# Three small constant loads issued by SyncE's queue in place of ScalarE's

**Profiler page.** How to read it: one execution, slowest core, us unless ns; L and a number is a source line. 1 busy time by engine, 2 the same in 40 slices (tenths; PEclk the granted TensorE clock), 3 DMA queues, 4 the chain that set the end, 5 groups by cost and what they waited for, 6 DMA issues and landing times.

```text
span 694.8 us, 16901 instructions
## 1 busy us (share of the span) xinstructions
PE 676.0 (97%) x6607; PEld 642.2 (92%) x6607; DVE 506.9 (73%) x1165; ACT 306.9 (44%) x679; POOL 236.4 (34%) x295
## 2 busy tenths in 40 slices
PE   8999999999999999999999999999999999999994
PEld 6878899999999999989999989999999999999994
DVE  6978877888988889878878765766657574747561
ACT  4554554545445454454544334444434342525230
POOL 5664010120401204011030362654545355453513
PEclk9999999999999999999999999999999999999998
DMA  8931000000000000000000412444354444343202
GB/s 253 279 95 30 2 1 18 7 17 15 19 17 4 18 17 19 18 3 17 18 19 19 127 54 93 107 104 116 82 141 90 106 103 92 99 86 97 30 8 22
DMA packets 33531, 42.82 MB, mean 62 GB/s; under 512 B 7522, under 2 KB 27124, under 8 KB 33467
## 3 DMA queue, kind: packets, MB, share of 16 engines
q1 hardware_dynamic: 20171, 27.85, 13.0%
q0 software_dynamic: 11120, 11.44, 9.4%
q10 hardware_dynamic: 2176, 2.64, 1.3%
HBM read 32.76 MB, written 10.25 MB: 62 GB/s over the span
## 4 chain that ended last, share of the span: by engine, by line
PE 76%; DVE 13%; issue 3%; SPq 2%; ACT 2%; DMA 1%; POOL 0%; POOLq 0%; ACTq 0%; DVEq 0%
PE pair L1563 12%; PE pair L1564 11%; PE pair L1565 11%; PE lone L1563 8%; PE lone L1565 7%; PE lone L1564 7%; PE pair L1681 4%; PE ct_ps L1691 4%; PE vt_ps L1668 3%; PE lone L1910 2%; PE pair L1734 2%; DVE vals L1163 2%; DVE zsum L1153 2%; DVE top L1144 2%; SPq L444 2%
## 5 line engine op out<-in xcount | busy, mean ns | idle before, releaser
L799 POOL DMA_INDIRECT out<-yrow,held x48 | 75.5, 1572 | 99.7 <-DVE yrow L1524 91.5
L1563 PE MATMUL pair<-xe_hi,fc_hi 128*128 128x384 f32 (+1 forms) x256 | 82.6, 323 | 0.8 <-issue 0.6
L1564 PE MATMUL pair<-xe_lo,fc_hi 128*128 128x384 f32 (+1 forms) x256 | 82.4, 322 | 0.0
L1565 PE MATMUL pair<-xe_hi,fc_lo 128*128 128x384 f32 (+1 forms) x256 | 82.3, 322 | 0.0
L1030 ACT ACTIVATE act_f<-pair 128x384 f32<-128x384 f32 (+1 forms) x120 | 48.7, 455 | 73.1 <-PE pair L1565 61.0
L863 ACT ACTIVATE expo<-expo 69x552 f32<-69x552 f32 x64 | 42.5, 664 | 56.3 <-DVE expo L1147 55.5
L778 POOL DMA_INDIRECT held<-token_rows,found_ix x48 | 54.3, 1132 | 33.4 <-issue 12.2
L849 ACT ACTIVATE qkv<-lone,bq_sb 128x276 f32<-128x276 f32 x95 | 46.1, 485 | 36.4 <-PE lone L1565 36.1
L849 ACT ACTIVATE qkv<-pair,bq_sb 128x276 f32<-128x276 f32 x97 | 47.1, 485 | 33.4 <-PE pair L1565 32.9
L1563 PE MATMUL pair<-xT_hi,wq_hi 128*128 128x276 f32 x194 | 59.9, 309 | 0.0
L1563 PE MATMUL lone<-xT_hi,wq_hi 128*128 128x276 f32 x190 | 58.5, 308 | 0.4 <-DVE z_row L1090 0.4
(11 more groups left out here) (269 smaller groups left out, 2003.5 us busy)
## 6 DMA issues: line engine op xcount, KB each, us to landing
raw_fc<-c_fc SPq DMA_DIRECT2D x8, 1024.0 KB, 5.8
raw_pj<-c_proj SPq DMA_DIRECT2D x8, 1024.0 KB, 5.9
raw<-w_qkv SPq DMA_DIRECT2D x6, 512.0 KB, 9.9
out<-h SPq DMA_DIRECT2D x8, 276.0 KB
token_rows<-sent POOLq DMA_DIRECT2D x7, 285.7 KB, 7.0
raw<-patches SPq DMA_DIRECT2D x3, 384.0 KB, 5.0
raw<-patches ACTq DMA_DIRECT2D x3, 384.0 KB, 7.2
raw<-w_l ACTq DMA_DIRECT2D x1, 1024.0 KB, 7.7
```

Source lines behind the costliest of these rows:

```text
L799: pool.indirect_dma_start(out, bass.IndirectOffsetOnAxis(ap=xg[p][0:n, t, D:D + 1].bitcast(U32), axis=0), yrow[p][0:n, t, :], None, bounds ...
L1563: pe.matmul(dst, l_hi, r_hi, start=(first and n == 0), stop=False)
L1564: pe.matmul(dst, l_hi, r_lo, start=False, stop=False)
L1565: done = pe.matmul(dst, l_lo, r_hi, start=False, stop=(last and n == len(terms) - 1))
```

**Timings so far.**

- median of 3 runs: 695.81 us (695.8 to 696.43)
- span of the profiled execution: 694.8 us
- busy TensorE / VectorE / ScalarE / GpSimd: 676.0 / 506.9 / 306.9 / 236.4 us
- granted clock of TensorE, 37 to 41, 41 to 45, 45 to 49 us: 1.00, 0.57, 1.00
- TensorE busy in 70 to 100 us: 28.83 of 30 us
- VectorE busy in 61 to 70 us: 8.86 of 9 us

**Task.**

```python
patches = patchify(x)                                  # 32*36 rows of 768
z = layernorm(layernorm(patches, g1, b1) @ W_proj + b_proj, g2, b2)
h = concat([cls, z], 1) + pos_emb
h = concat([h, txt], 1)                                # 32 x 69 x 256
a = layernorm(h)
q, k, v = a @ q_w + q_b, a @ k_w + k_b, a @ v_w + v_b  # 16 heads of 64
h = h + softmax(q @ k.T / 8) @ v @ l_w.T + l_b
t = layernorm(h)
logits = t @ w_g                                       # top 2 of 8 experts, capacity, 256 -> 1024 -> 256
h = h + moe(t, logits, c_fc, c_proj)
```

**Change tried.** The three loads leave ScalarE's program and stand in SyncE's, behind the last text loads and ahead of the row moves of tile 5. Semaphores and waits are the same.

```diff
             move_rows(4)
             for run in TEXT_RUNS[2:]:
                 load_text(run, slice(1, GROUPS), s_texts)
+            sp.dma_start(bq_sb[:, :], b_qkv).then_inc(s_const, 16)
+            sp.dma_start(bl_sb[:, :], b_l).then_inc(s_const, 16)
+            sp.dma_start(wg_sb[:, :, :], w_g.rearrange("(k p) n -> p k n", p=128)).then_inc(s_const, 16)
             for i in range(5, PT - 1):
                 move_rows(i)
             sp.dma_start(parts_of[:, :, :], id_parts).then_inc(s_parts, 16)
...
                 if NOW < i <= 6:
                     high_wq(i - 1)
-                if i == 5:
-                    act.dma_start(bq_sb[:, :], b_qkv).then_inc(s_const, 16)
-                    act.dma_start(bl_sb[:, :], b_l).then_inc(s_const, 16)
-                    act.dma_start(wg_sb[:, :, :], w_g.rearrange("(k p) n -> p k n", p=128)).then_inc(s_const, 16)
                 if i == 4:
```

**Outcome.** The edit cost 0.73% of the run time.

The changed kernel takes 701.34 us (median of six runs, 699.09 to 705.32) where the kernel before took 696.04 (six runs, 695.4 to 698.11): 5.3 us more by the medians. The ratio is 1.0073, 95% interval 1.0053 to 1.0092, which is 5.1 us. One execution out of ten of the first kernel under the experiments took 923.01 us at a granted clock of 0.653, a slow state that the ratio there leaves out.

What follows compares the result with a forecast made beforehand. It took ScalarE's wait for the constants to delay the first scores, with TensorE full behind them to the end; +3.1 us later scores and +0.4 us lower clock gave +3.5 us, so 699.3 us, 696.7 to 702.0 eight times in ten.

Steps and rivals of the forecast that it cites:

- The constants land at about 55 us, behind the text loads: In SyncE's queue: if it keeps its order, the three loads land after the text, seen landed at 54.5 us.
- The scores start 3.1 us later: At TensorE's first scores: they start 0.9 us after the constants land, at 55.9 us instead of 52.79.
- TensorE may come out at a lower clock, an estimated 0.4 us: Ahead of the scores: TensorE idles some 5 us and may then run at a lower clock, costing 0.4 us.
- The rest of the patch stage starts about 1.4 us earlier: Before attention: without the three issues, ScalarE's idle 1.47 us goes and later patch work starts about 1.4 us earlier.
- The granted clock of 0.57 behind the issues, from which the forecast hoped for more: In the patch stage: the 4 us behind ScalarE's idle time ran at clock 0.57, so perhaps over 1.4 us gained.
- The rival forecast of 694.4 us: Small loads overtake the text, land by 51 us, patch stage keeps 1.4 us; faster by over 0.2% was given 0.10.
- Behind the scores the shift is kept: After the scores: VectorE is nearly full and TensorE full to the end, so the 3.1 us delay stays.
- The row moves behind, 2.4 us later, cost nothing: In SyncE's queue behind the new issues: row moves come 2.4 us later, but their rows are wanted some 30 us on.

Runs made afterwards that it cites:

- the first kernel under the experiments: The changed kernel with the three loads put ahead of the last three text loads in SyncE's queue: 696.27 us, ratio 1.0006 to the kernel before.

**Why the prediction was right, and where its steps were not.**

The main cause is ScalarE's wait for the three constants ahead of its first projection copy. In the changed kernel it stood idle 6.46 us there, with its release by the landing of the gate weights. The same three loads issued a second time by SyncE at the same place, with ScalarE's own loads kept and nothing waiting on the new ones, left the time at 696.26 us (696.07 before); the loads issued by SyncE early enough to have landed left it at 696.27. So all of the loss of 5.1 to 5.3 us hangs on that wait: some 3.5 us are the scores' later start, some 1.6 to 1.8 us the lower clock that TensorE has behind its own idle time.

- **"The constants land at about 55 us, behind the text loads": right in time, incomplete in mechanism.** The profiled execution lost 2.86 us before the change acts; with that taken off they land at 55.2. But they do not wait for the text as a whole. Of the three text loads issued ahead of them, that of 23 rows runs through one lane of the queue (one of 16 DMA engines), piece by piece at 24 GB/s, and only the part of each constant that goes through that lane is late: 45 of 48 increments were there 3.57 us before the next one. With that load put behind the constants the kernel took 696.81 us; with the larger one of 32 rows put behind instead it took 701.53 us.
- The Trainium skill, "DMA: Bandwidth & Descriptors", section "Why a DMA increments its semaphore by 16 and not by 1", says that the number of engines that a hardware-generated DMA uses is the largest one up to 16 that divides the slowest dimension, size-1 dimensions left out, of both its source and its destination. By that rule 23 partitions go through one engine, 32 and 128 through sixteen. These traces agree: a floor of 24 GB/s while the 23-row load runs, and one increment in sixteen late for each constant.
- **"The scores start 3.1 us later": the size was 3.4 to 3.5.** The changed kernel shows 3.4 with the slow start taken off. The changed kernel with 28 spare matmuls in TensorE's idle time begins its scores at 55.55 us, the kernel before with the loads issued twice at 52.03, 3.52 apart.
- **"TensorE may come out at a lower clock, an estimated 0.4 us": the term that was mis-sized.** The 0.4 was worked out from no row, and the idle time ahead of the scores was 3.43 us, not some 5. The cost is 1.8 us by the trace: 4.69 us from the scores to the first exponential instead of 2.85, with a granted clock of 0.60 from 57 to 61 us. With 28 spare matmuls in the idle time the clock stayed at 1.00, the stretch took 2.86 us, and the kernel 699.7 us against 701.34. This term makes 1.4 of the 2.0 us by which the time came out above the 699.3 forecast; the scores' start makes another 0.3.
- **"The rest of the patch stage starts about 1.4 us earlier": wrong.** With the loads in SyncE's queue ahead of the text, so that ScalarE neither issues nor waits, the kernel took 696.27 us. ScalarE's patch copy did begin 1.43 us earlier, and VectorE used it no earlier, 40.01 against 39.88 us: it was busy with norms ahead of it in its own order, and GpSimd's row scales behind came no sooner. ScalarE's 1.47 us lay in VectorE's shadow. The granted clock of 0.57 behind the issues, from which the forecast hoped for more, does not go with them: it was 1.00 where ScalarE issued the three loads just the same and SyncE repeated them. The sum did not need this step. The rival forecast of 694.4 us did, in which the loads land in time and the patch stage's gain is kept, and the kernel that had just these conditions took 696.27.
- **"Behind the scores the shift is kept": right.** From the fourth exponential to the last one both kernels need the same 323.0 us.
- **"The row moves behind, 2.4 us later, cost nothing": right, though the delay was smaller.** In the changed kernel they begin 1.7 us later. The kernel before with the loads issued twice began them at 49.27 us against 48.07, though its text loads were issued 0.5 us earlier, and took 696.26 us.

Unsettled is why executions of the changed kernel spread over 699.09 to 705.32 us: the profiled one lost 2.86 us before the change acts, in a part where both programs are alike. Its granted clock was 0.50 from 10.0 to 13.4 us, where the kernel before had 1.00; whether that is the cause is not shown.

**What to carry to other kernels.**

An issue that blocks an engine is worth moving only if somebody takes up that engine's result sooner; look in the timeline at the consumer, not at the idle time. A small load takes its place behind what the queue still has in each single lane, so before moving it look for large loads with an awkward number of partitions (here 23) ahead of it, and for its first reader's time. And count a stall of TensorE at more than its length: here 3.5 us of delay brought 1.8 us of slower clock with them.

**What the runs showed of the hardware that was not expected.**

- Landing times of loads that share a semaphore mislead. On the shared semaphore the bias load showed 2.6 us and the gate weights 5.8; on its own, in the same place, the bias load showed 6.6. The view counts the first 16 increments as the first load's, whichever load they came from.
- The length of an issue depends on the queue's state, not only on the load. The gate weights' issue took 1.61 us on ScalarE's queue behind a 1 MB load and 0.43 us on SyncE's. Behind the 23-row text load the next issue was held instead. In the changed kernel's chain of work (below) the 32-row load took 3.26 us to issue. With the 32-row load moved behind the constants, the biases were next in line and their issue took 3.23 us, against 0.62 in the changed kernel. What holds it was not tried.

```profile
47.45 0.25 SPq L470
47.70 0.04 issue
47.75 3.26 SPq L470
```

- The granted clock between 41 and 45 us differed between profiled executions with hardly any effect on the time: 0.57 in the kernel before (span 694.8 us), 1.00 with the loads issued by SyncE ahead of the text (span 694.2 us) and with the loads issued by both (span 694.0 us).
